# First wave into the experts by two halves, with the order of three stages changed, in a two-layer gated cross-attention kernel on one core

### What does this kernel compute?

```python
x = x + tanh(g_xattn[0]) * L0_xattn(layernorm(x), ctx)   # quantised linear layers, 16 heads of 8, 8 key heads
x = x + tanh(g_ffn[0])   * L0_ffn(layernorm(x))          # 8 experts, the best 2 of each token weighted, silu
x = x + tanh(g_xattn[1]) * L1_xattn(layernorm(x), ctx)
x = x + tanh(g_ffn[1])   * L1_ffn(layernorm(x))          # per-batch mixed weights, gelu

# L0_xattn: x -> rms norm -> 8 bit rounding -> wq; ctx the same -> wk, wv; softmax(q k) v;
#           layer norm (gamma, beta) -> rms norm -> rounding -> wo
# L0_ffn:
logits = flat @ router_w                                  # T x 8
w, idx = top_k(softmax(logits), 2); w = w / sum(w)
h = silu(einsum('td,edf->etf', flat, w1))                 # every expert for every token
out = einsum('etd,te->td', einsum('etf,efd->etd', h, w2), cw)
```

### Which lines change?

At the seam the projection of wave 0 is made in two products of two batches, ahead of the turning of outputs in its step; VectorE adds and takes statistics by halves, GpSimd takes two roots of two columns, VectorE normalises by halves, and the tokens are turned and copied by halves, with the second values_by_key between the two turns and one product of ones after them. In the first stage the second context turn goes into ring o, there are three products of ones for two, the queries are dequantised ahead of the first key bias on VectorE, and the first maxima are turned ahead of the first context values. In the experts, turn_experts(1), route(1) and route_weights(1) go one expert later. The diff, cut to its core:

```diff
-NORMS = ["ctx0", ("q0", 0), ("q0", 1), ("mid0", 0), ("rms0", 0), ("moe", 0), ("mid0", 1), ("rms0", 1), ("moe", 1),
+NORMS = ["ctx0", ("q0", 0), ("q0", 1), ("mid0", 0), ("rms0", 0), ("moe0", 0), ("moe0", 1), ("mid0", 1), ("rms0", 1), ("moe", 1),
...
-            def turn_context(layer, i):
+            def turn_context(layer, i, ring="t"):
                 src = y if layer else yq
...
-                turn((f"y{layer}T", i), "t",
+                turn((f"y{layer}T", i), ring,
...
+                    if layer == 0 and i == POST_STEP + 6:
+                        pe.wait_ge(sem("w0q"), 3)
+                        for half in range(2):
+                            post0_half(half)
                     if i >= TURN_O and (i - TURN_O) % 2 == 0:
                         turn_outputs(layer, (i - TURN_O) // 2)
-                    if layer == 0 and i == POST_STEP + 6:
-                        pe.wait_ge(sem("w0q"), 3)
-                        post0(0)
                     if LAG <= i < STEPS + LAG:
                         values(layer, i - LAG)
                     beside(i)
...
+            def post0_half(half):
+                wait_read(pe, ("post0T", 0))
+                product(("post0_half", half), "t",
+                        lambda p: [(p[:, k * TOK:(k + 1) * TOK], linT[:, tokens(2 * half + k)], w0q[:, Z_O:Z_ALL])
+                                   for k in range(2)])
+
+            def turn_experts_half(half):
+                pe.wait_ge(sem("lin_moe"), half + 1)
+                turn(("moeT_half", half), "t",
+                     lambda p: [(p[:, k * TOK:(k + 1) * TOK], lin[:, 0, 2 * half + k, :], 128) for k in range(2)])
+
+            def wait_experts_turned(w):
+                if w:
+                    wait_read(pe, ("moeT", w))
+                else:
+                    for half in range(2):
+                        wait_read(pe, ("moeT_half", half))
...
             def turn_experts(w):
-                pe.wait_ge(sem("lin_moe"), w + 1)
+                pe.wait_ge(sem("lin_moe"), w + 2)
                 turn_wave(("moeT", w), lin[:, w, :, :])
...
             def route(w):
-                wait_read(pe, ("moeT", w))
+                wait_experts_turned(w)
...
             pe.wait_ge(sem("loaded_const"), 16)
             pe.wait_ge(sem("loaded_y"), 16)
-            for i in range(WAVES):
-                turn_context(1, i)
-            idle_products(2)
+            pe.wait_ge(sem("cleared_o"), 2)
+            turn_context(1, 0)
+            turn_context(1, 1, "o")
+            idle_products(3)
 
             pe.wait_ge(sem("loaded_w1"), 16)
             for i in range(WAVES):
                 keys1(i, "as"[i])
-            pe.wait_ge(sem("cleared_o"), 2)
             idle_products(4, rings["o"][1][:, 0:128])
...
             scores_for_max(0, 0)
             scores_for_max(0, 1, "s")
             scores_for_max(0, 2)
+            turn_maxima(0, 0)
             pe.wait_ge(sem("w0q"), 2)
             context_values(0, "o")
-            turn_maxima(0, 0)
 
...
                 if i == POST_STEP + 7:
                     values_by_key(0)
                 if i == POST_STEP + 8:
+                    turn_experts_half(0)
                     values_by_key(1)
                 if i == POST_STEP + 9:
-                    turn_experts(0)
+                    turn_experts_half(1)
+                    idle_products(1)
...
                     turn_post0(1)
                 if n == 3:
                     post0(1)
-                if n == 4:
+                if n == 5:
                     turn_experts(1)
-                if n == 5:
+                if n == 6:
                     route(1)
                 if n == E0 + 1:
...
             inverse_root(("rms0", 0))
-            inverse_root(("moe", 0))
+            for half in range(2):
+                inverse_root(("moe0", half))
             inverse_root(("mid0", 1))
             routed(0)
...
+            def turned_half(half):
+                key = ("moeT_half", half)
+                move(key, linT[:, half * 2 * TOK:(half + 1) * 2 * TOK], bank(key)[:, 0:2 * TOK])
...
                 if i == POST_STEP + 7:
                     values_by_key(0)
                 if i == POST_STEP + 8:
+                    turned_half(0)
+                if i == POST_STEP + 9:
+                    turned_half(1)
                     values_by_key(1)
-                if i == POST_STEP + 9:
-                    turned("moeT", 0)
...
-                if n == 4:
+                if n == 5:
                     turned("moeT", 1)
...
                         post_quantised(0)
+                    if layer == 0 and i == POST_STEP + 6:
+                        for half in range(2):
+                            experts_half(half)
...
+            def experts_half(half):
+                key = ("post0_half", half)
+                wait_full(dve, key)
+                xs = flat(x[:, 2 * half:2 * half + 2, :])
+                dve.scalar_tensor_tensor(out=xs, in0=bank(key)[:, 0:2 * D], scalar=tg[:, 0:1], in1=xs, op0=ALU.mult,
+                                         op1=ALU.add).then_inc(bank_free(key), 1)
+                wait_read(dve, key)
+                statistics(("moe0", half), lambda k: x[:, 2 * half + k, :], 2)
+
+            def experts_norm_half(half):
+                normalise(("moe0", half), lambda k: lin[:, 0, 2 * half + k, :], lambda k: x[:, 2 * half + k, :],
+                          2).then_inc(sem("lin_moe"), 1)
...
+            dequantise(lin_tile(0), ("q0", 0), range(WB), 128, "lin_q0", 2)
+            scale_weights("qk")
             wait_full(dve, ("k1", 1))
             dve.wait_ge(sem("loaded_bias1"), 16)
             keys1(1, 0)
-            dequantise(lin_tile(0), ("q0", 0), range(WB), 128, "lin_q0", 2)
-            scale_weights("qk")
             keys1(1, 1).then_inc(bank_free(("k1", 1)), 1)
             dve.wait_ge(sem("loaded_const"), 16)
             mask_keys0(0, 0)
...
-                if i == POST_STEP + 6:
-                    experts_statistics(0)
+                if i == POST_STEP + 7:
+                    experts_norm_half(0)
                 if i == POST_STEP + 8:
-                    experts_norm(0)
+                    experts_norm_half(1)
...
-                if n == 5:
+                if n == 6:
                     route(1)
-                if n == 6:
+                if n == 7:
                     route_weights(1)
```

More of the change, by code:

```diff
@@ L59 @@
 Z_Q, Z_K, Z_V, Z_O, Z_ALL = 0, 256, 384, 448, 576
-NORMS = ["ctx0", ("q0", 0), ("q0", 1), ("mid0", 0), ("rms0", 0), ("moe", 0), ("mid0", 1), ("rms0", 1), ("moe", 1),
+NORMS = ["ctx0", ("q0", 0), ("q0", 1), ("mid0", 0), ("rms0", 0), ("moe0", 0), ("moe0", 1), ("mid0", 1), ("rms0", 1), ("moe", 1),
          ("q1", 0), ("q1", 1), *(("ffn1", m) for m in range(len(GROUPS)))]
 NORM_FORM = {"ctx0": (1.0 / D, 1e-6), "q0": (1.0 + 1e-6, 1e-11), "mid0": (1.0, 1e-5), "rms0": (1.0 / D, 1e-6),
-             "moe": (1.0, 1e-5), "q1": (1.0, 1e-5), "ffn1": (1.0, 1e-5)}
+             "moe": (1.0, 1e-5), "moe0": (1.0, 1e-5), "q1": (1.0, 1e-5), "ffn1": (1.0, 1e-5)}
 RUNS = [(h, c, max(h * NK, c * CH), min((h + 1) * NK, (c + 1) * CH)) for h in range(HG) for c in range(NC)]
@@ L692, in inverse_root @@
                 scale, eps = NORM_FORM[kind]
-                n, p = (8, NK) if kind == "ctx0" else (GROUPS[key[1]][1] if kind == "ffn1" else WB, 128)
+                n, p = (8, NK) if kind == "ctx0" else (GROUPS[key[1]][1] if kind == "ffn1" else
+                                                        2 if kind == "moe0" else WB, 128)
                 if kind in ("ctx0", "rms0"):
```

### What does the profiler show before the change?

One profiled execution on the slowest core, in us unless ns is written; L12 is line 12 of the kernel. 1 busy time (PEld: TensorE's weight loads), 2 busy tenths in 40 slices (PEclk: granted clock), 3 DMA queues, 4 the chain that ended last, 5 costly groups with the idle time before them and its releaser, 6 DMA issues.

```text
span 236.7 us, 4771 instructions
## 1 busy us (share of the span) xinstructions
PE 218.6 (92%) x1814; PEld 162.0 (68%) x1814; DVE 133.9 (57%) x440; ACT 108.2 (46%) x233; POOL 30.1 (13%) x55
## 2 busy tenths in 40 slices
PE   0798999999996999979999999899999998999895
PEld 0664666766785667658666768557676776899894
DVE  4887864667978554574951354925464435456221
ACT  4687395443553234354358314263445454202362
POOL 0702000042203202020140000300010112030000
PEclk9999999999999599999999999999999999999999
DMA  6999200000001420000000000000000000020011
GB/s 183 355 417 426 119 0 3 0 3 0 3 3 10 27 18 3 0 0 3 1 0 0 3 0 0 0 4 0 3 3 0 4 0 0 3 89 3 11 33 47
DMA packets 15164, 10.51 MB, mean 44 GB/s; under 512 B 10798, under 2 KB 13982, under 8 KB 14631
## 3 DMA queue, kind: packets, MB, share of 16 engines
q1 hardware_dynamic: 15143, 10.22, 13.8%
HBM read 9.37 MB, written 0.53 MB: 42 GB/s over the span
## 4 chain that ended last, share of the span: by engine, by line
PE 78%; DVE 12%; ACT 3%; DMA 2%; issue 2%; POOL 1%; SPq 0%; ACTq 0%; DVEq 0%
PE ps_s L272 19%; PE ps_a L272 16%; PE ps_o L459 10%; PE ps_o L374 10%; PE ps_t L265 8%; PE ps_t L272 8%; PE ps_o L272 4%; PE ps_t L628 3%; DMA x<-in_x 2%; DVE st L1015 2%; DVE lin L1080 1%; DVE mx L1094 1%; DVE x L1140 1%; DVE x L1224 1%; POOL rstd L703 1%
## 5 line engine op out<-in xcount | busy, mean ns | idle before, releaser
L850 ACT ACTIVATE p<-ps_s 103x768 f32<-103x768 f32 x32 | 25.9, 810 | 34.0 <-PE ps_s L272 34.0
L1094 DVE TENSOR_REDUCE mx<-ps_a 128x8 f32<-128x616 f32 x31 | 24.7, 798 | 20.2 <-PE ps_a L272 19.9
L459 PEld LDWEIGHTS ps_o<-moe,p 128*128 128x128 f32 x256 | 30.6, 192 | 5.3 <-issue 5.3
L459 PE MATMUL ps_o<-moe,p 128*128 128x128 f32 x256 | 31.3, 276 | 0.3 <-DVE x L1224 0.3
L1224 DVE SCALAR_TENSOR_TENSOR x<-ps_o,cw,x 128x128 f32<-128x128 f32 x64 | 18.0, 344 | 22.2 <-PE ps_o L459 22.1
L374 PE MATMUL ps_o<-p,vm 103*36 103x128 f32 x384 | 27.1, 277 | 0.0
L374 PEld LDWEIGHTS ps_o<-p,vm 103*36 103x36 f32 x384 | 18.9, 112 | 7.0 <-issue 6.5
L994 ACT ACTIVATE q<-ps_o,mb 128x128 f32<-128x128 f32 x32 | 9.1, 368 | 21.5 <-PE ps_o L272 15.0
L272 PE MATMUL ps_a<-linT,moe 128*128 128x512 f32 x32 | 16.9, 656 | 0.0
L869 ACT ACTIVATE p<-ps_s 128x1024 f32<-128x1024 f32 x8 | 8.2, 1024 | 18.9 <-PE ps_s L272 18.9
L869 ACT ACTIVATE p<-ps_a 128x1024 f32<-128x1024 f32 x8 | 8.2, 1024 | 18.1 <-PE ps_a L272 18.1
(11 more groups left out here) (176 smaller groups left out, 354.0 us busy)
## 6 DMA issues: line engine op xcount, KB each, us to landing
tw<-in_tw SPq DMA_DIRECT2D x2, 2048.0 KB, 14.5
moe<-in_moe SPq DMA_DIRECT2D x2, 1024.0 KB, 8.4
x<-in_x SPq DMA_DIRECT2D x1, 512.0 KB, 5.5
base<-in_base SPq DMA_DIRECT2D x2, 256.0 KB, 7.5
attn<-mb_row SPq DMA_DIRECT2D x1, 512.0 KB, 3.7
out<-x SPq DMA_DIRECT2D x8, 64.0 KB, 1.5
w<-in_w SPq DMA_DIRECT2D x1, 384.0 KB, 5.7
mw<-in_ctx SPq DMA_DIRECT2D x1, 308.0 KB
```

The lines of the kernel that those rows point to most:

```text
L459: ins = pe.matmul(p[:, k * D:(k + 1) * D], hT[:, n % 2, c, k * TOK:(k + 1) * TOK], moe2[:, n % E0, c, :], start=(c == 0), stop=(c == CK0 - 1))
L850: act.activation(p32[0:CH, n % PRING, :, :], bank(key)[0:CH, :, 0:NC * TOK], ACT.Exp).then_inc(bank_free(key), 1)
L1094: dve.tensor_reduce(mx[:, b % 3, a, :].rearrange("t (r c) -> t r c", r=SIDES)[:, :, 32:32 + HG], bank(key)[:, :, 0:KEYS].rearrange("t r (h ...
```

### How fast was the old version?

| | |
|---|---|
| time, median of 3 runs | 238.36 us (237.27 to 238.37) |
| the profiled execution: its time / its span | 238.86 us / 236.7 us |
| busy: TensorE / VectorE / ScalarE / GpSimd | 92% / 57% / 46% / 13% of the span |
| chain that ended last, by engine | PE 78%, DVE 12%, ACT 3%, DMA 2%, issue 2% |
| granted TensorE clock in 40 slices of 5.9 us, in tenths | 9 in all but the fourteenth, 5 there |

### What was predicted before the run?

TensorE was taken to end the chain of waits, losing time to gaps and half clock. Terms 0.5 + 3.4 + 1.3 + 0.4 = 5.6 us (2.2 if the clock falls); likeliest, with a little given back, 233.3 us, range 231.8 to 236.6.

### What happened to the run time?

Change in run time: -1.6%.

The changed kernel took 233.84 us (median of 4 runs, 233.75 to 234.38), the kernel before 237.85 us beside it (4 runs, 237.27 to 238.37): a ratio of 0.9837, 95% interval 0.9802 to 0.9872. The profiled execution of the changed kernel took 233.75 us with a span of 231.9 us.

The account below looks back on a forecast made before the run.

Parts of the forecast that it names:

- The clock: Behind the seam: with the gaps broken, the clock stays up with three chances in four, saving 3.4 us.
- The whole seam: At and behind the seam: the router's earlier start, 0.5 us, and the clock held up, 3.4 us.
- The two waits: At the seam: TensorE's waits for normalised tokens and their copy, 2.27 us, shrink to about 1.2 us.
- the router to start 0.5 us sooner: Behind the seam: only about 0.5 us sooner, as VectorE's work stays and GpSimd does one root more.
- The second wave's turn: In the experts: turning the second wave's tokens one expert later hides a wait of 1.32 us, counted as 1.3.
- The first stage: Maxima turned ahead of 0.69 us of context products; VectorE is full there, so about 0.4 us comes through.
- The way to the other side: At the seam: pieces in shared banks lengthen the wait, the clock falls earlier, time near 240 us; slower: 0.05.

### Why was the prediction right, and where its sizes were off?

The prediction gave 233.3 us and a range of 231.8 to 236.6; 233.84 us was measured, 1.6% less than the kernel before (1.3 to 2.0%). The main cause is TensorE's clock behind the seam. Before, TensorE waited there for VectorE and ScalarE, its granted clock fell to 0.50, that is 1.2 GHz, and the router and the first expert products ran at that level; with the change it stays at 1.00. With the seam alone put back the clock fell again and the kernel took 236.19 us, 2.35 us more. With the whole wave kept at the seam, and the waits there filled with products of ones instead, it took 234.52 us and the clock stayed up. So 1.67 of the 2.35 us come back with the clock alone, without tokens that arrive sooner; the other 0.68 us is no more than the doubt of the two measurements (ratios of 0.9858 and 0.9837, each known to about 0.3%). The rest of the gain is that of the second wave and of the first stage.

That the time came so close is partly luck. The prediction counted a gain of 5.1 us from 238.36 us, and 4.01 us was measured; the clock's term was too large and the first stage's too small, and these two errors partly cancel.

- **The clock, predicted at 3.4 us with three chances in four.** The mechanism was right, the term too large. It was summed from one profiled execution (router 1.85 us, first expert products 3.61 and 2.31 us), in which the mean granted clock was 0.986; in 18 of 20 further executions of the kernel before it was 0.992 or 0.993, so about half as much time was spent at half clock. The whole seam, predicted at 3.9 us with the earlier router, measured 2.35 us.
- **The two waits to shrink to 1.2 us and the router to start 0.5 us sooner, besides 0.4 us from the first stage.** In the profiles 1.07 and 0.45 us of waiting were left, a wait of 0.29 us for a bank came on top, and the router started 0.41 us sooner in all, 0.19 of it because x landed earlier. VectorE sets this: the first half's root was ready at 71.94 us, but VectorE reached its normalisation at 73.78 us, behind the output of another batch and that batch's statistics in its list.

  ```profile
  73.78 0.60 DVE L1108 TENSOR_SCALAR lin<-x,mv,rstd 128x128 f32<-128x128 f32 x2
  ```

  Against the whole wave the halves brought 0.14 us to the router's start, counted from the landing of x, because the pieces still stand in VectorE's order. The Trainium skill (Perfetto Trace Analysis, section Optimizing Scalar/DVE Operations) says that where Scalar and Vector "aren't saturated" but hold up other engines, breaking up instructions "may allow work to be completed sooner". VectorE was busy for 58% of the span here, and the gain in these profiles is those 0.14 us.
- **The second wave's turn, predicted at 1.3 us.** Right: with it put back alone the kernel took 235.27 us, 1.43 us more (about 1.0 us by the ratios), and TensorE waited 1.3 us more for VectorE's normalised tokens.
- **The first stage, predicted at 0.4 us.** Too small by the medians: with it put back alone the kernel took 235.10 us, 1.26 us more. The 0.4 us is what turning the maxima first gives, 0.33 us between the landing of x and the fourth product for the maxima in the two profiles. What was missed is the second context turn, for which the prediction has no term: in the order of before it waits about 0.5 us for VectorE to free its bank. This counts when TensorE's early products are slow, and they are so for a time that differs from run to run (the same product of keys 1.20, 1.43 and 2.26 us in three profiles). In the profile of before they became fast early, so the stage looked bound by VectorE; with the first stage put back, the profiled execution had them slow, and TensorE stood on the chain from 9.17 us to 16.3 us. Between two profiles with about equally slow products (2.22 and 2.26 us) the order of the stage was worth 0.91 us. How often the products are slow, and so how much of the 1.26 us is the order itself, stays open.
- **The way to the other side** (the pieces make the seam wait longer, the clock falls earlier) did not come: even without the product of ones at the seam the mean clock was at 0.997 or above in four runs of four, and the time was 234.04 us.

Put back one at a time, the three parts cost 2.35, 1.43 and 1.26 us, 5.04 us in all, where the change as a whole gained 4.01 us. As ratios to the kernel before, timed beside each, they are 0.94, 0.43 and 0.52%, in sum 1.89% against 1.63%; each ratio is known to about 0.3%, so the parts add up within that. The same shows on one chip: at a mean clock of 0.992 or 0.993 the kernel before took 238.11 us (median of eleven runs) and the one with the seam put back 235.97 us (six runs), so the second wave and the first stage together gave 2.14 us, less than the 2.69 us that they cost singly.

Left open: what decides whether the clock falls, and for how long. The whole wave with fewer products of ones waited 0.86 and 0.44 us and fell in three runs of four; the halves without any waited 0.29, 1.07 and 0.67 us and did not fall. The sum of the waits does not order these two. The longer fall came in two of 20 runs of the kernel before and in four of ten with its seam alone put back.

### What carries over to other kernels?

Before a loss to TensorE's clock is priced, compare the mean granted clock of the profiled execution with that of several timed ones: one profile can show twice the usual loss. A wait of TensorE ahead of a dense stretch can cost more than its length, as it did here, and it is worth putting real work of the kernel, or products nobody reads, into it. Splitting the work that it waits for brings that work sooner only as far as the other engine's own order lets the first piece go ahead. A turn that waits for another engine can be mended by issuing it one independent block later, which was worth 1.0 to 1.4 us here.

### What did the runs show of the hardware?

The granted clock read 1.00 from the first product on in all these profiles, yet the same product of keys (128 x 308, four instructions) took between 1.20 and 2.26 us at 12 to 13 us into the span. An estimate of its two durations comes from expert products of 512 columns in the kernel before, where the granted clock read 0.50 and 1.00:

```profile
78.79 3.76 PE L272 MATMUL ps_a<-linT,moe 128*128 128x512 f32 x4
...
86.49 1.88 PE L272 MATMUL ps_a<-linT,moe 128*128 128x512 f32 x4
```

308/512 of these is 2.26 and 1.13 us. By its duration the product of keys thus ran at either level, or changed over within, so the column seems not to show the clock's first rise; no row shows that rise itself. The Trainium skill (TensorE: Matmul & The Clock Gate, section What's actually happening) calls the slow start "run-variable", the number of slow products differing between runs of one kernel. These profiles agree: the product of keys took 1.20 us in the profile of before and 2.26 us with the same order of the first stage.

GpSimd's root took 0.70 us for two columns, 1.01 us for four and 1.66 us for eight, so two halves cost 1.40 us in place of 1.01.
